# Attention row sums: VectorE adds the weights of four heads in one instruction instead of three, and GpSimd's addition of the fourth is removed

### What does this kernel compute?

```python
scores = jnp.einsum('bhqd,bhkd->bhqk', q, k) * scale
causal = jnp.tril(jnp.ones((T, T), dtype=bool))
w = jnp.where(causal, jax.nn.relu(scores - ATTN_THRESHOLD), 0.0)
w = w / (jnp.sum(w, axis=-1, keepdims=True) + EPS)
out = jnp.einsum('bhqk,bhkd->bhqd', w, v)
```

### What was edited?

VectorE's addition covers all four heads (2048 columns instead of 1536). GpSimd's addition and its semaphore are gone, with the waits of ScalarE and TensorE on it; GpSimd keeps only the masks. The sums are the same numbers.

```diff
         def w_free(act, g, i, j):
                 if need:
                     eng.wait_ge(added, g * ADDS + need)
-                    eng.wait_ge(added_pool, g * ADDS + need)
...
         # VectorE
-                        total = acc[:, chunk % 2, 0:HG - 1, :]
+                        total = acc[:, chunk % 2, :, :]
...
-                            prev = w[:, (step - 1) % 4, 0:HG - 1, :]
+                            prev = w[:, (step - 1) % 4, :, :]
...
-                        nc.vector.tensor_tensor(total, prev, w[:, step % 4, 0:HG - 1, :], ALU.add).then_inc(added, 1)
+                        nc.vector.tensor_tensor(total, prev, w[:, step % 4, :, :], ALU.add).then_inc(added, 1)
...
         # GpSimd
-                adds = chunk = 0
                 for kind, i, j in plan:
-                    if kind == "a" and j % CHUNK:
-
-                        step = step_of(i, j)
-                        relu_done(pool, g, step, 1)
-                        total = acc[:, chunk % 2, HG - 1, :]
-                        if j % CHUNK == 1:
-
-                            pool.wait_ge(chunk_done, g * CHUNKS + chunk + 1)
-                            prev = w[:, (step - 1) % 4, HG - 1, :]
-                            relu_done(pool, g, step - 1, 1)
-                        else:
-                            pool.wait_ge(added_pool, g * ADDS + adds)
-                            prev = total
-                        pool.sem_inc(pool_passed, 1)
-                        nc.gpsimd.tensor_tensor(total, prev, w[:, step % 4, HG - 1, :],
-                                                ALU.add).then_inc(added_pool, 1)
-                        adds += 1
-                        chunk += ends_chunk(i, j)
                     if kind == "t" and j >= TB * i:
...
         # TensorE
                         pe.wait_ge(added, g * ADDS + need)
-                        pe.wait_ge(added_pool, g * ADDS + need)
```

More of the change, by code:

```diff
@@ L563, in attention @@
         masked, pv_done, chunk_done = sem("masked"), sem("pv_done"), sem("chunk_done")
-        added, added_pool = sem("added"), sem("added_pool")
+        added = sem("added")
         num_out, den_out, rden_ready, o_ready = sem("num_out"), sem("den_out"), sem("rden_ready"), sem("o_ready")
```

### Where does the old version spend its time?

How to read it: one execution, slowest core, us unless ns; L and a number is a source line. 1 busy time by engine, 2 the same in 40 slices (tenths; PEclk the granted TensorE clock), 3 DMA queues, 4 the chain that set the end, 5 groups by cost and what they waited for, 6 DMA issues and landing times. The chain is left out here.

```text
span 2761.1 us, 42174 instructions
## 1 busy us (share of the span) xinstructions
PE 2368.5 (86%) x13533; PEld 1193.4 (43%) x13533; DVE 1659.8 (60%) x1924; ACT 1344.6 (49%) x1720; POOL 1264.8 (46%) x677
## 2 busy tenths in 40 slices
PE   6999978888898888898888988887978999898990
PEld 3888833333333333333333333333436655454450
DVE  3444247888677889578887778894778221121122
ACT  2333257677576777576776767771331121121120
POOL 0000037878567789478776677791000122222220
PEclk8999989999899999899999999998998999999995
DMA  5444393103261003630033610036542699999987
GB/s 183 168 182 167 153 211 75 24 5 73 49 140 39 5 5 73 142 71 19 5 73 65 125 39 6 4 73 208 201 148 74 232 342 341 321 348 342 305 263 261
DMA packets 222180, 383.96 MB, mean 139 GB/s; under 512 B 15440, under 2 KB 99440, under 8 KB 222000
## 3 DMA queue, kind: packets, MB, share of 16 engines
q1 hardware_dynamic: 199152, 320.84, 39.1%
q0 software_dynamic: 18624, 52.54, 7.0%
q10 hardware_dynamic: 4224, 8.39, 0.8%
HBM read 288.08 MB, written 93.60 MB: 138 GB/s over the span
## 5 line engine op out<-in xcount | busy, mean ns | idle before, releaser
L705 POOL TENSOR_TENSOR at_acc<-at_acc,at_w 128x512 f32<-128x512 f32 x368 | 927.1, 2519 | 87.8 <-POOL at_acc L705 49.8
L668 DVE TENSOR_TENSOR at_acc<-at_acc,at_w 128x1536 f32<-128x1536 f32 x368 | 934.8, 2540 | 12.6 <-ACT at_w L636 1.4
L734 PE MATMUL s_ps<-at_q_stack,at_k_stack 128*128 128x512 f32 (+3 forms) x2304 | 666.2, 412 | 112.8 <-ACT at_w L636 81.3
L636 ACT ACTIVATE at_w<-s_ps 128x1024 f32<-128x1024 f32 (+1 forms) x576 | 548.8, 953 | 244.2 <-PE s_ps L734 243.6
L734 PEld LDWEIGHTS s_ps<-at_q_stack,at_k_stack 128*128 128x128 f32 x2304 | 390.4, 194 | 632.1 <-ACT at_w L636 472.1
L631 ACT ACTIVATE at_w<-s_ps 128x1024 f32<-128x1024 f32 (+1 forms) x576 | 549.3, 954 | 216.1 <-PE s_ps L734 146.1
L753 PE MATMUL num_ps<-at_w,at_vals 128*32 128x512 f32 (+3 forms) x4608 | 592.1, 586 | 53.7 <-POOL at_w L716 43.0
L1393 POOL DMA_INDIRECT acc_scratch<-e_y,e_to_rows x64 | 100.5, 1570 | 395.7 <-issue 220.8
L716 POOL TENSOR_SCALAR_AFFINE_SELECT at_w<-at_w 128x512 f32<-128x512 f32 x128 | 110.9, 869 | 320.0 <-ACT at_w L636 297.9
L753 PEld LDWEIGHTS num_ps<-at_w,at_vals 128*32 128x32 f32 x4608 | 97.3, 109 | 269.2 <-issue 205.8
L676 DVE TENSOR_SCALAR at_rden<-den_ps 128x512 f32<-128x512 f32 x32 | 22.1, 692 | 284.7 <-PE den_ps L757 284.7
(11 more groups left out here) (206 smaller groups left out, 2624.8 us busy)
## 6 DMA issues: line engine op xcount, KB each, us to landing
at_k_stack<-k_scratch SPq DMA_DIRECT2D x136, 256.0 KB, 5.7
at_q_stack<-q_scratch SPq DMA_DIRECT2D x136, 256.0 KB, 8.8
first_wg<-in_L_ffn_w_gate_dram SPq DMA_DIRECT2D x16, 1536.0 KB, 8.6
first_wu<-in_L_ffn_w_up_dram SPq DMA_DIRECT2D x16, 1536.0 KB, 12.8
first_wd<-in_L_ffn_w_down_dram SPq DMA_DIRECT2D x16, 1536.0 KB, 11.8
e_wg<-in_L_ffn_w_gate_dram SPq DMA_DIRECT2D x16, 1536.0 KB
e_wu<-in_L_ffn_w_up_dram SPq DMA_DIRECT2D x16, 1536.0 KB
e_wd<-in_L_ffn_w_down_dram SPq DMA_DIRECT2D x16, 1536.0 KB, 12.1
```

The source lines that it names most:

```text
L636: nc.scalar.activation(w[:, step % 4, 2:4, q0:], s_ps[:, 2:4, q0:], ACT.Relu, bias=SHIFT).then_inc(relu[1], 1)
L668: nc.vector.tensor_tensor(total, prev, w[:, step % 4, 0:HG - 1, :], ALU.add).then_inc(added, 1)
L705: nc.gpsimd.tensor_tensor(total, prev, w[:, step % 4, HG - 1, :], ALU.add).then_inc(added_pool, 1)
L734: last = nc.tensor.matmul(s_ps[:, bank, q0:], kst[:, h, j * P:(j + 1) * P], qst[:, i % 4, h, q0:], start=True, stop=True)
```

### How long did it take before?

| | before |
|---|---|
| median of 3 runs | 2768.65 us (2765.45 to 2770.98) |
| profiled execution, first to last instruction | 2761.1 us; no other time of it is on record |
| mean granted TensorE clock | 0.942 of full speed |
| busy: TensorE matmul, VectorE, ScalarE, GpSimd | 86%, 60%, 49%, 46% |
| addition by VectorE (128x1536 onto `acc`) | 368, mean 2540 ns |
| addition by GpSimd (128x512 onto `acc`) | 368, mean 2519 ns |
| first addition of a chunk (VectorE, GpSimd) | 40 each |
| quarter reciprocal of VectorE (128x128) | 128, mean 945 ns |
| triangle mask of GpSimd (128x512) | 128, mean 869 ns |

### What happened to the run time?

Faster: a run takes 4.8% less time than it did.

The kernel after takes 2635.47 us (median of 3 runs, 2632.39 to 2640.71) against 2768.65 us before: a ratio of 0.952, 95% interval 0.950 to 0.954, or 133 us less. The prediction was 2668 us, between 2625 and 2712. The profiled executions of the two kernels differ by 127 us (2761.1 and 2633.7 us), and what follows is read from them.

What follows compares the result with a forecast made beforehand. The additions, not TensorE, were taken to set the pace in long query tiles. Of 60.7 + 43.0 + 36.8 = 140 us of waits about 40 stay, so 2768 - 100 = 2668 us, between 2625 and 2712.

Steps and rivals of the forecast that it cites:

- the two adders hold each other up: In long query tiles, VectorE's and GpSimd's simultaneous additions delay each other: VectorE's takes 2725 ns in the median, 1744 at its shortest.
- The pace before that the forecast read off, 2.67 us: Long query tiles before the change: eleven VectorE additions in a row take 29.35 us, 2.67 us each.
- an addition of four heads takes about 2.28 us: VectorE in long tiles: at most 2.33 us scaled from the shortest time, estimated 2.28, against TensorE's 2.12 us a step.
- TensorE's wait of 43 us for masks vanishes nearly whole: At diagonal steps, GpSimd is idle once its additions are gone, so nearly all 43.0 us of mask waits go.
- of the other 97 us of waits: ScalarE's wait for additions and TensorE's for a chunk's last addition: about 40 us left standing, for reciprocals and VectorE's pace.
- The reciprocals: Quarter reciprocals at each long tile's start, about 6 us in all, still put VectorE behind.
- the 100 forecast for all waits together: Gain of some 100 us, from 140 us of waits on the path with about 40 left standing.

### Why was the prediction right in direction and range, and where its sum was off?

**The main cause.** Before, VectorE's and GpSimd's additions held each other up, and the slowed pair set the pace of the long query tiles, one step for each 128 keys. With GpSimd's additions taken out of the kernel before and VectorE's left as they were, the median of VectorE's addition of three heads fell from 2725 to 1759 ns and the time by 7.4%, to 2557.83 us. With 408 additions of GpSimd on a spare tile put into the kernel after, which no engine waited for, VectorE's addition of four heads rose from 2293 to 3251 ns and the time from 2635 to 2971.27 us. The change swaps a joint pace of about 2.77 us a step for VectorE's own 2.33 us. The masks are not the main cause: with GpSimd's masks alone left out of the kernel before, it took 2732.43 us, 1.0% less (0.7 to 1.3), and VectorE's additions stayed at 2726 ns. That one instruction does the work of two is the smaller part of the gain: with VectorE's addition in the kernel after split into three heads and one, it took 2684.12 us, some 49 us more.

**The step that the two adders hold each other up, which makes 2725 ns of 1744.** Right. With 408 fills by GpSimd, which only write, put into the kernel after, the cause narrows: at 1382 ns each they occupied GpSimd a little longer than its lone additions (1.27 us), and the kernel took 2639.16 us with VectorE's additions at 2293 ns. What is left points to operand reads as the clash. The Trainium skill, page "SBUF — State Buffer", section "Who interferes with whom", says that a VectorE instruction with two SBUF inputs contends with a GpSimd instruction that reads SBUF, and not with one that only writes it; both halves agree with these runs (3251 ns beside GpSimd's additions, 2293 ns beside its fills). It also calls the port pair that the two engines share an exclusive lock. The traces come close: at their shortest the two additions take 1.74 and 1.26 us, 3.00 us in sum, and together they came every 2.77 us, so some 0.23 us of the pair still overlapped. The pace before that the forecast read off, 2.67 us, is a mean over eleven additions of which the first took 1.75 us; the steady pace was 2.77 us.

**The step that an addition of four heads takes about 2.28 us, a little over TensorE's 2.12 us a step.** Right: 2293 ns in the median, and in the long tiles TensorE's steps came every 2.33 us once VectorE had fallen behind. What this still costs is about 78 us, the distance to the 2557.83 us of the run in which VectorE adds three heads and GpSimd none.

**The step that TensorE's wait of 43 us for masks vanishes nearly whole, as GpSimd is then idle.** Missed in part. It fell by 28 us, to 14.9 us. GpSimd was idle when a step on the diagonal, which it masks, arrived, but VectorE's additions still ran, and a mask that meets one is held up. The masks of the kernel after (shortest, median and longest duration in ns):

```profile
L696 POOL TENSOR_SCALAR_AFFINE_SELECT at_w<-at_w x128: 629/635/2680, 365.3 to 1735.5; 128x512 f32<-128x512 f32 x128
```

In that trace 72 masks run with no addition beside them and take at most 0.65 us; the 56 that overlap an addition take 1.51 us in the median. So the mean grew from 869 ns before to 1039 ns. Of VectorE's additions 24 are longer than 2.3 us (2.60 to 2.63 us), each of them beside a mask. A mask reads SBUF and adds nothing, which fits the clash of reads. With GpSimd's additions left out of the kernel before, where VectorE adds three heads and does not fall behind, the mean mask took 669 ns and TensorE waited 1.9 us for masks. No run took the masks out of the kernel after.

**The step that of the other 97 us of waits (60.7 of ScalarE for the additions, 36.8 of TensorE for the last addition of a chunk) about 40 stay.** This term was mis-sized, because it was put together from the wrong wait. ScalarE's 60.7 us of waiting for additions was taken as TensorE's share; after the change that wait is 85.5 us, in 188 short pieces, while TensorE's own listed wait for ScalarE went from 80.8 to 4.1 us. TensorE's wait for the last addition of a chunk, from which some was expected, did not move (36.8 to 36.0 us): at 2.33 us an addition VectorE still ends a chunk, up to 16 steps, behind TensorE. The reciprocals, given as a reason for the 40, were put at about 6 us a tile: four of 945 ns are 3.8 us, and only with the scaling beside them does it come to 6 us. Counted on TensorE, idle time in the attention fell from 186 to 91 us: 95 us instead of the 100 forecast for all waits together. That the two are so near is luck: the masks gave less than forecast, the chunk's wait nothing, and TensorE's wait for ScalarE more.

**What the sum left out.** TensorE's matmuls themselves took 32 us less (1315.6 to 1283.6 us busy in the attention), while the granted clock there rose from 0.96 to 0.98. In the traces 112 us of this busy time before and 54 us after lie at the lower level of the clock. Where eight matmuls of the kernel before ran at that level they took 1.94 instead of 1.07 us, so the higher level would have saved 45% of their time. 45% of the 58 us that no longer lie there is 26 us, an estimate of the clock's part in the 32 us. 95 + 32 = 127 us, the whole shortening of the attention. So the forecast of 100 us was short by about the part that the clock gave back.

### What carries over to other kernels?

Where an instruction's median lies far above its shortest time and its shape does not explain it, look for a neighbour that holds it up. Here the shortest time (1744 ns) was the price once the neighbour was gone (1759 ns). Splitting an addition over two engines helps only if the two do not stop each other; here a third more work on one engine ended sooner than the shared work. And the worth of a faster pace is read from the distance between the starts of TensorE's steps and from TensorE's own idle time, not from the wait of an engine in between, which can grow while the time falls, as ScalarE's did here (60.7 to 85.5 us).

### What did the runs show of the hardware that was not expected?

A wait of TensorE can cost more than its length. In the kernel before, a wait of 4.38 us for a late mask is followed by matmuls at nearly half pace. Timeline of that place, then the windows (length us, busy us of PE, PEld, DVE, ACT and POOL, granted clock, DMA share, GB/s):

```profile
722.03 1.07 PE L753 MATMUL num_ps<-at_w,at_vals 128*32 128x512 f32 x8
...
728.27 1.94 PE L753 MATMUL num_ps<-at_w,at_vals 128*32 128x512 f32 x8 [4.38 <-POOL at_w L716]
```

```profile
723.00:728.00 5.00, 0.90 (x8) 0.65 (x4) 4.69 (x2) 2.11 (x3) 4.82 (x3) 0.78 0.00 0
728.00:738.00 10.00, 8.87 (x78) 3.23 (x78) 0.53 (x1) 1.78 (x4) 3.31 (x5) 0.77 0.01 2
```

Eight matmuls that took 1.07 us ahead of the wait take 1.94 us behind it, at a mean granted clock of 0.77 in the ten microseconds that follow, a stretch partly at the lower of the two levels (1.2 and 2.4 GHz). The clock is at 0.78 already in the five microseconds that hold the wait. Not every wait did this: in the trace of the kernel before, such a group takes 1.93 to 1.94 us behind six of the eight mask waits of 3 us or more and about 1.2 us behind the other two. In the kernel after, whose mask waits are 1.64 us at most, it takes 1.07 us behind the four longest. No run changed a wait alone, so that the wait brings the lower clock is read from these places and not shown. Across the kernels the clock of the attention orders the busy time of the same matmuls: 0.94 and 1342 us with GpSimd's spare additions put into the kernel after, 0.96 and 1316 us before, 0.98 and 1284 us after, 0.99 and 1261 us with GpSimd's additions taken out of the kernel before.
